# A vision tower on one core: two of eight key masks made by GpSimd instead of VectorE

### Which function is being tuned?

```python
def _L0_tok_ref(x, w1, b1, w2, b2, pos_emb):
    ...                                    # x: 4 images, 64 channels, 56 x 56; 8 heads of 8, windows of 4 x 4
    qkv = xt @ w1.T + b1
    ...                                    # shift by half a window, cut into windows
    wei = jnp.einsum('bhijpe,bhijqe->bhijpq', Q, K) / scale
    wei = wei + pos_emb[rel[..., 0], rel[..., 1]]
    ...                                    # masks of the last row and column of windows
    attn = jax.nn.softmax(wei, axis=-1)
    out = jnp.einsum('bhijpq,bhijqe->bhijpe', attn, V)
    ...
    return out @ w2.T + b2
```

### Which lines change?

GpSimd makes the masks of heads 6 and 7, after its shift of the scores of one unit and ahead of the root of another. VectorE makes the other six. A new semaphore counts GpSimd's two masks per unit; the readers of `km` (TensorE's scores) and the writer of `kk` (ScalarE's bias step) wait for six of the old and two of the new.

```diff
+            "last_heads_masked",
...
+            def mask_last_heads(u):
+
+                g.wait_ge(S["keys_biased"], u + 1)
+                if u >= 1:
+                    g.wait_ge(S["win_scores_ready"], u)
+                for k, hh in enumerate((NH - 2, NH - 1)):
+                    g.tensor_scalar(km[:, :, hh, :], halves(kk), cs[:, C_HEAD + hh:C_HEAD + hh + 1], None, ALU.mult).then_inc(S["last_heads_masked"], 1)
+                    g.wait_ge(S["last_heads_masked"], 2 * u + k + 1)
...
                 u = unit_of(it, 2)
                 if u is not None:
                     s_shift(u)
+                u = unit_of(it, 1)
+                if u is not None:
+                    mask_last_heads(u)
                 u = unit_of(it, 5)
                 if u is not None:
                     root(u, ln_s[:, :])
...
                 if u >= 1:
-                    a.wait_ge(S["key_head_masked"], 8 * u)
+                    a.wait_ge(S["key_head_masked"], 6 * u)
+                    a.wait_ge(S["last_heads_masked"], 2 * u)
                 a.activation(kk, bank[1][:, 0:UC], ACT.Identity, bias=bkc).then_inc(S["keys_biased"], 1)
...
                 t.wait_ge(S["queries_placed"], 2 * u + 2)
-                t.wait_ge(S["key_head_masked"], 8 * u + 8)
+                t.wait_ge(S["key_head_masked"], 6 * u + 6)
+                t.wait_ge(S["last_heads_masked"], 2 * u + 2)
...
                     v.tensor_scalar(var_, q_, 1.0 / C, EPS, ALU.mult, ALU.add).then_inc(S["variance_ready"], 1)
-                masks(6)
                 if uo is not None:
                     residual(uo)
```

### What did one profiled run look like?

One profiled execution on the slowest core, in us unless ns is written; L12 is line 12 of the kernel. 1 busy time (PEld: TensorE's weight loads), 2 busy tenths in 40 slices (PEclk: granted clock), 3 DMA queues, 4 the chain that ended last, 5 costly groups with the idle time before them and its releaser, 6 DMA issues.

```text
span 1013.7 us, 29036 instructions
## 1 busy us (share of the span) xinstructions
PE 936.5 (92%) x11923; PEld 606.7 (60%) x11923; DVE 750.1 (74%) x1588; ACT 654.4 (65%) x1428; POOL 215.0 (21%) x287
## 2 busy tenths in 40 slices
PE   4689999857999999999999999999999999999992
PEld 3567777623566666666666666666666666765551
DVE  6479999978776778777877787778777786324775
ACT  3578988713666666667666666666666666736671
POOL 3346765540000000000000000000000000101785
PEclk9799999966999999999999999999999999989996
DMA  9550000000000000000000000000000000001333
GB/s 155 70 67 4 4 4 4 4 2 1 2 1 2 2 2 1 2 2 2 2 1 3 1 2 1 2 2 2 2 2 2 2 1 2 2 1 43 77 91 91
DMA packets 48746, 16.71 MB, mean 16 GB/s; under 512 B 44200, under 2 KB 48360, under 8 KB 48616
## 3 DMA queue, kind: packets, MB, share of 16 engines
q1 hardware_dynamic: 48192, 14.28, 8.6%
q10 hardware_dynamic: 424, 0.58, 0.2%
HBM read 11.51 MB, written 6.49 MB: 18 GB/s over the span
## 4 chain that ended last, share of the span: by engine, by line
PE 83%; DVE 6%; issue 3%; ACT 3%; SPq 2%; POOL 2%; DMA 1%; ACTq 0%; POOLq 0%; DVEq 0%
PE banks L1078 26%; PE bank L1060 23%; PE bank L1000 5%; PE banks L1060 3%; PE bank L1155 2%; PE banks L1000 2%; ACT scr L720 2%; PE bank L909 2%; PE banks L872 2%; DVE scr L1408 2%; PE bank L1144 1%; PE bank L884 1%; PE bank L927 1%; PE banks L895 1%; PE banks L1144 1%
## 5 line engine op out<-in xcount | busy, mean ns | idle before, releaser
L773 ACT ACTIVATE scr<-bank,sc 128x320 f32<-128x320 f32 (+1 forms) x856 | 385.3, 541 | 162.2 <-PE bank L1060 156.9
L1408 DVE TENSOR_REDUCE scr<-bank 128x1 f32<-128x512 f32 x500 | 314.5, 683 | 27.4 <-PE bank L1000 22.7
L1078 PE MATMUL banks<-scr,xv 128*64 128x320 f32 (+1 forms) x1920 | 303.8, 430 | 0.0
L1060 PE MATMUL bank<-scr,xt 128*64 128x320 f16 (+1 forms) x3424 | 278.3, 298 | 0.4 <-DVE scr L1420 0.4
L1060 PEld LDWEIGHTS bank<-scr,xt 128*64 128x64 f16 x3424 | 193.4, 110 | 71.8 <-issue 14.7
L601 POOL TENSOR_TENSOR ln_s<-ln_s,nhalf 128x5 f32<-128x5 f32 x50 | 60.0, 1201 | 565.6 <-DVE ln_s L1206 494.3
L1078 PEld LDWEIGHTS banks<-scr,xv 128*64 128x64 f32 x1920 | 129.9, 137 | 67.7 <-issue 9.9
L1000 PE MATMUL bank<-xt,scr 64*128 64x512 f16 x500 | 94.3, 393 | 5.9 <-DVE scr L1408 5.3
L1408 DVE TENSOR_REDUCE scr<-banks 128x1 f32<-128x512 f32 x100 | 68.5, 685 | 27.8 <-PE bank L1000 27.1
L1333 DVE TENSOR_SCALAR scr<-scr,cs 128x320 f32<-128x320 f32 x160 | 72.4, 500 | 1.3 <-ACT scr L699 1.3
L1436 DVE RECIPROCAL scr<-bank 128x3 f32<-128x3 f32 (+1 forms) x39 | 6.7, 172 | 89.2 <-PE bank L1036 89.2
(11 more groups left out here) (235 smaller groups left out, 1318.7 us busy)
## 6 DMA issues: line engine op xcount, KB each, us to landing
scr<-in_x SPq DMA_DIRECT2D x6, 756.0 KB, 8.3
tokens<-scr SPq DMA_DIRECT2D x20, 160.0 KB, 2.1
out<-tokens SPq DMA_DIRECT2D x52, 56.0 KB
scr<-in_experts SPq DMA_DIRECT2D x8, 129.0 KB, 2.1
scr<-in_x SPq DMA_DIRECT2D x2, 476.0 KB, 7.9
scr<-in_x SPq DMA_DIRECT2D x2, 280.0 KB, 6.2
cs<-in_cst ACTq DMA_DIRECT2D x1, 342.0 KB, 4.4
wt<-in_wts SPq DMA_DIRECT2D x1, 299.0 KB, 4.1
```

The costliest lines, as they stand in the source:

```text
L773: a.activation(p32[g % NP][:, HF * hf:HF * hf + half(i)], out_bank("E", i, k, hf)[:, 0:half(i)], ACT.Exp, scale=sc[:, 1:2]).then_inc(S["ex ...
L1060: l = t.matmul(bk_[64 * side:64 * side + 64, 0:n], xt[:, c0:c0 + 64], q[i % 3][:, n * hf:n * hf + n], start=j == 0, stop=j == 1)
L1078: l = t.matmul(bank[4][64 * hf:64 * hf + 64, 0:half(i)], xv[:, kt, :], p32[s % NP][:, HF * hf:HF * hf + half(i)], start=k == 0, stop=k == ...
L1408: v.tensor_reduce(mxk[i % 2][:, n // NKC, k:k + 1], out_bank("M", i, n, side)[:, 0:KC], AX.X, ALU.max).then_inc(S["job_used"], 1)
```

### What were the times without the change?

| What | us |
|---|---|
| median of 3 runs | 1016.24 |
| profiled execution, span | 1013.7 |
| profiled execution, its own time | 1015.52 |
| TensorE matmuls busy | 936.5 (92%) |
| VectorE busy | 750.1 (74%) |
| ScalarE busy | 654.4 (65%) |
| GpSimd busy | 215.0 (21%) |

### What happened to the run time?

The kernel now needs 0.58% more time.

The changed kernel took 1021.44 us (median of 9 runs), the kernel before 1015.28 us (median of 9 runs on the same chips); the ratio is 1.0058, with a 95% interval of 1.0037 to 1.0080. So it is slower, by about 6 us. One of the changed kernel's nine runs took 4983.21 us at a granted clock of 0.17 and does not enter the ratio. The profiled execution took 1021.36 us, its span is 1019.6 us.

What follows compares the result with a forecast made beforehand. The prediction took the local stage to run mostly against TensorE, with VectorE and ScalarE close behind. A loss of 0 to 0.2 us over 17 full units, 0 to 3.5 us, gave 1,018 us, range 1,012 to 1,026 us.

Steps and rivals of the forecast that it cites:

- TensorE is what the stage mostly runs against, VectorE and ScalarE follow closely: Local stage, stretch shown: TensorE busy 18.85 of 20 us, ScalarE 17.57, VectorE 17.53.
- A mask with its handover takes 0.6 us on GpSimd, both 1.2 us: GpSimd, right after its shift: two added masks of 320 elements, estimated from L584, which took 0.71 us.
- GpSimd has the room: it waits 2.39 us before the root: GpSimd's round in the local stage: its 2.39 us wait before the root has room for the masks' 1.2 us.
- The two engines hold each other up, VectorE loses 0.9 us a unit and gains 0.68: VectorE beside GpSimd's masks, at L1369 and the second mask pair: a unit loses 0.2 us instead of gaining 0.7.
- The last mask comes 0.2 us later, within the 0.7 us by which the masks are ahead of the scores: Ahead of TensorE's scores: VectorE's last mask, now the sixth, comes 0.2 us later, within 0.7 us of slack.
- The total: Local stage: 0 to 0.2 us lost over 17 full units, 0 to 3.5 us, so about 1,018 us.

### Why was the prediction right, and where it was wrong?

The main cause of the measured outcome is that GpSimd's round became full, the round being all that it does from one unit's shift (the maximum subtracted from the scores) to the next unit's. Two masks take 2.4 us there; over nine of the local stage's rounds its busy time rose from 50.31 to 72.50 us, the rest was handovers but for 0.4 us, and the rounds grew from 8.44 to 8.92 us, with TensorE and ScalarE waiting for the masks. The chain of work that ended last went through GpSimd for 10% of the span, where it was 2%. What shows it: with a microsecond of other work taken off GpSimd (its root replaced by a product, 1.20 to 0.20 us) the changed kernel took 1015.6 us and stood 0.07% above the kernel before instead of 0.58%, while the same edit in the kernel before moved it by 0.10%. A smaller part of the loss, 2.1 us in the profiled executions, arose before the fifth shift, in the fill of the stage; making the first unit's masks earlier gave back 0.4 us of it there, and why it arose is not shown.

- "TensorE is what the stage mostly runs against, VectorE and ScalarE follow closely": right. With the pair of masks made by no engine the kernel took 1012.58 us against 1014.49 us, so VectorE's 0.68 us a unit were worth about 0.1 us.
- "A mask with its handover takes 0.6 us on GpSimd, both 1.2 us": this is the step that failed. A mask took 1.20 us on average (1.08 us the shortest), a pair 2.3 to 2.6 us, twice what the sum counted with. The estimate was taken from a two-input operation of 315 elements that took 0.71 us, as if equal sizes took equal times; the mask has one tile and one column of scalars as inputs, and took longer than that.
- "GpSimd has the room: it waits 2.39 us before the root": true for 1.2 us, not for 2.4. The wait before the root was read as slack, but what it holds is also the start of the next shift: the masks, the root, the four operations of scaling and two or three band copies follow on each other, and with 2.4 us more the round came to 8.6 us and above, over the 8.44 us of a mean round before. The prediction looked at one wait and didn't add up the engine's round.
- "The two engines hold each other up, VectorE loses 0.9 us a unit and gains 0.68": that VectorE gets back much of what it is spared was right, the share was not. In the nine rounds VectorE was busy 1.05 us less, 0.12 us a unit: of the 0.68 us that it was spared, 0.56 us came back as longer operations. The forecast put 0.9 us beside 1.2 us of mask work, at the rate seen beside the shift. The work was twice as long and cost less: those of VectorE's masks that ran beside GpSimd's and not beside a shift lost 8.0 us in 20 units, 0.40 us a unit (summed over the records of the trace, against 0.38 us for an undisturbed mask). The other 0.15 us or so come from shifts, copies and scaling steps of GpSimd that now run beside other masks than before.

  The Trainium skill, in "SBUF — State Buffer", section "Who interferes with whom", has it that an operation of VectorE in a two-port mode, which such a multiplication can enter, and one of GpSimd can't hold their shared pair of SBUF ports together, and that the later one waits for the whole of the other. Beside the shift the traces agree: a single mask of VectorE beside a shift of 1.28 us took 1.43 us in the kernel before, ending 0.2 us behind it, where a pair undisturbed by GpSimd took 0.68 us. Beside GpSimd's masks they don't: a mask of VectorE that started at 144.11 us, inside a GpSimd mask running from 143.71 to 144.81 us, took 0.37 us, as if alone, and the next one 0.58 us. There the measurement decides.
- "The last mask comes 0.2 us later, within the 0.7 us by which the masks are ahead of the scores": wrong in its consequence, since it held for VectorE's masks only. GpSimd's own masks became the last: 13 waits of ScalarE and 9 of TensorE ended with them, 25.3 and 17.1 us in all, of which 11.6 and 10.8 us in the first unit.
- The total: 1,018 us was forecast, with 0 to 3.5 us of loss, and 6 us were measured. The direction held, and the time lies in the range of 1,012 to 1,026 us, but in part by luck, since the reason given for the loss, VectorE's collisions, was not the main one. Of the three outcomes with a chance the likeliest, within 0.5% (0.63), did not come; 0.58% slower is the one that had 0.27, though the interval reaches down to 0.37%. The two errors about GpSimd made the forecast too low.

What stays open: with one mask on GpSimd the kernel was still 0.29% slower (0.08 to 0.49%), though GpSimd had idle time again. VectorE's seven masks cost as much as eight had, and in nine rounds it was busy 73.54 us where it had been 71.20, so the collisions took back what it was spared, and probably added to the time; no run here isolates that. How much of the loss the late first masks are stays open too: with them made earlier the kernel was 0.35% slower than the kernel before (0.21 to 0.49%) instead of 0.58% (0.37 to 0.80%), and these intervals overlap.

### What carries over to other kernels?

Before work goes to an engine with a low share of busy time, add up that engine's round in the stage in question with the new work at its measured price and with the handovers between its operations, and compare it with the round of the kernel as it is. Here GpSimd, busy for 21% of the whole span, was busy for 50 of 76 us in nine rounds; nine pairs of masks of 2.4 us make that 72 us, which still seems to fit, and only the 7.4 us of handovers that were measured with them bring it to 79 us, over the 76. A wait in the middle of an engine's round is no free room for work longer than it, and when the moved operation holds up the engine that it was taken from, most of what that engine is spared comes back as longer operations. What the removal is worth at best can be had first, by a run in which nobody does the work: here 0.2%.

### What did the runs show of the hardware?

- A multiplication of a 128 x 320 tile in fp32 with a column of scalars took GpSimd 1.08 us at the shortest, 1.11 us in the median and 1.20 us in the mean, 1.45 us the longest; VectorE takes 0.34 us for it (half of a pair's 0.68). On GpSimd an operation with two tiles of 315 elements took 0.71 us, the cast of 315 elements 0.45 us, and the shift with two inputs of 640 elements 1.28 us. So with equal elements the operation with the scalars was the slowest of the three; whether that lies in the scalars or in its writing in runs of 16 elements, no run here tells. The Trainium skill, in "GPSIMD Engine Reference", section "4.1 Engine selection", advises VectorE for elementwise work and calls GpSimd about two times slower with two inputs and roughly at line rate with one; here the one-tile mask took 3.3 times what it takes on VectorE (1.11 against 0.34 us), and the measurement decides.
- How long VectorE is held off depends on what GpSimd does, not only on how long. In the changed kernel VectorE's mask, 0.38 us undisturbed, took up to 1.44 us beside a GpSimd shift of 1.28 us, but 0.37 to 0.65 us beside a GpSimd mask of 1.08 us or more. Why, no run here tells.
- The power of five elements per partition took GpSimd 1.20 us, a product of the same tiles 0.20 us.
- Taking time out of the fill of the stage didn't shorten it: with the first unit's two masks made ahead of the second image, the first shift came 5.8 us earlier, the fifth 0.4 us.
